# A layer norm's root moved to PSUM, and the loads, early transposes and last stores of a graph kernel reordered

## The diff under test

The change does five things.

- The norm's variance, its scratch `y2v` and a copy of the root, `rstd_ps`, lie in the last columns of the PSUM tile `to_cols`. The column operations of a Newton step, one for each tile with the scalar from a column, are replaced by operations over all tiles at once.
- x is loaded in five parts of 4, 4, 8, 8 and 8 blocks, where it had four of 8, and adj's first piece is loaded between the fourth and the fifth.
- VectorE's three early transposes of adj stand before turn 7, rhs 4 and rhs 6, where they stood before turn 5, turn 7 and rhs 5. ScalarE's issues of the first chunk's later quarters each move by one group.
- Seven matmuls with `ones` whose result nobody reads stand at the start of TensorE's program; `ones` is set before `ident`; ScalarE's table load and first tanh stand after the first part of x.
- The last chunk's stores go out by the queues of SyncE and of ScalarE, two quarters each; SyncE had all four.

```diff
-LN_STEPS = 4 + 2 * NEWTON
+LN_STEPS = 4 + 3 * NEWTON
-    EARLY = [("turn", 5), ("turn", 7), ("rhs", 5)]
+    X_PARTS = [4, 4, 8, 8, 8]
+    X_FIRST = 4
+    WARM_UP = 7
+    EARLY = [("turn", 7), ("rhs", 4), ("rhs", 6)]
...
-        var = sb("var", [P, TILES])
         rstd = sb("rstd", [P, TILES])
-        minus_half = sb("minus_half", [P, TILES])
+        y2 = sb("y2", [P, TILES])
...
-        y2v = to_cols[:, CH - TILES:CH]
+        var, y2v, rstd_ps = (to_cols[:, CH - k * TILES:CH - (k - 1) * TILES] for k in (1, 2, 3))
...
# SyncE; ScalarE has the same order of parts
             load_x(0)
...
-            for g in range(1, PIECES):
-                load_x(g)
-            for s in range(PIECES):
+            for part in range(1, X_FIRST):
+                load_x(part)
+            load_piece((0, 0), 0)
+            for part in range(X_FIRST, len(X_PARTS)):
+                load_x(part)
+            for s in range(1, PIECES):
                 load_piece((0, 0), s)
...
                 sp.wait_ge(normed, NORMS - len(PARTS) + k + 1)
-                for q in range(QUARTERS):
+                for q in SP_QUARTERS:
...
# ScalarE
             load_x(0)
+            act.wait_ge(consts, 1)
+            nc.scalar.activation(signs[:, 0:1], ones[:, 0:1], ACT.Tanh)
...
-                    if 0 < g < GROUPS - 1:
-                        load_quarter((0, 0), (g + 1) // 2, ACT_QUARTERS[(g + 1) % 2])
+                    if g >= 2:
+                        load_quarter((0, 0), g // 2, ACT_QUARTERS[g % 2])
...
+            for k, (at, tiles) in enumerate(PARTS):
+                act.wait_ge(normed, NORMS - len(PARTS) + k + 1)
+                for q in ACT_QUARTERS:
+                    act.dma_start(rows_out(rows_of(1, LAST), q)[:, at:at + tiles, :],
+                                  n_rows[SQ * q:SQ * (q + 1), LAST[2], at:at + tiles, :])\
+                        .then_inc(stored[LAST[2]], 16)
...
# VectorE, root()
-                    nc.vector.tensor_scalar(h, mean_var[:, 0:tiles, 1], EPS, -0.5, ALU.add, ALU.mult)
                     nc.vector.tensor_scalar(v, mean_var[:, 0:tiles, 1], EPS, None, ALU.add).then_inc(ln_step, 1)
                     waited(ln_step, base + 3)
-                    nc.vector.tensor_scalar(r.bitcast(i32), v.bitcast(i32), -0.5, float(RSQRT_SEED), ALU.mult, ALU.add)\
-                        .then_inc(ln_step, 1)
+                    for y in (r_ps, r):
+                        ins = nc.vector.tensor_scalar(y.bitcast(i32), v.bitcast(i32), -0.5, float(RSQRT_SEED),
+                                                      ALU.mult, ALU.add)
+                    ins.then_inc(ln_step, 1)
                     for n in range(NEWTON):
-                        waited(ln_step, base + 4 + 2 * n)
-                        for k in range(tiles):
-                            ins = nc.vector.tensor_scalar(y2v[:, k:k + 1], r[:, k:k + 1], r[:, k:k + 1], h[:, k:k + 1],
-                                                          ALU.mult, ALU.mult)
+                        k = base + 4 + 3 * n
+                        waited(ln_step, k)
+                        nc.vector.scalar_tensor_tensor(out=m, in0=r_ps, scalar=-0.5, in1=r, op0=ALU.mult, op1=ALU.mult)\
+                            .then_inc(ln_step, 1)
+                        waited(ln_step, k + 1)
+                        nc.vector.tensor_tensor(t, v, m, ALU.mult).then_inc(ln_step, 1)
+                        waited(ln_step, k + 2)
+                        for y in (r_ps, r)[n // (NEWTON - 1):]:
+                            ins = nc.vector.scalar_tensor_tensor(out=y, in0=t, scalar=1.5, in1=r, op0=ALU.add,
+                                                                 op1=ALU.mult)
                         ins.then_inc(ln_step, 1)
-                        waited(ln_step, base + 5 + 2 * n)
-                        nc.vector.scalar_tensor_tensor(out=r, in0=y2v[:, 0:tiles], scalar=1.5, in1=r,
-                                                       op0=ALU.add, op1=ALU.mult).then_inc(ln_step, 1)
...
# TensorE
+            pe.wait_ge(consts, 1)
+            for _ in range(WARM_UP):
+                nc.tensor.matmul(stage[0][:, 0:P], ones[:], ones[:], start=True, stop=True)
```

More of the change, by code:

```diff
@@ L131, in build @@
         x_blocks = x.rearrange("(s q b j) f -> s q j b f", q=QUARTERS, b=PB, j=SQ)
+        x_starts = [sum(X_PARTS[:k]) for k in range(len(X_PARTS))]
         def quarter_of(s, q):
@@ L144, in rows_out, with x_of, x_in, part_with @@
             return dst.rearrange("(m h i) f -> h i m f", h=2, i=SQ)[half]
[L146 to L150, removed]
+        def x_of(part, q):
+            at = x_starts[part]
+            return x_rows[SQ * q:SQ * (q + 1), at:at + X_PARTS[part], :]
+        def x_in(part, q):
+            span, at = divmod(x_starts[part], PB)
+            return x_blocks[span][q][:, at:at + X_PARTS[part], :]
+        def part_with(block):
+            return max(k for k, at in enumerate(x_starts) if at <= block)
         def half_in(slot, h):
@@ L205, in g_nodes @@
             return t[:, span, e, q, :, :]
-        x_loaded = [sem(f"x_loaded{g}") for g in range(PIECES)]
+        x_loaded = [sem(f"x_loaded{k}") for k in range(len(X_PARTS))]
         proj_loaded = sem("proj_loaded")
@@ L328, in _ @@
         def _(pool):
+            nc.gpsimd.memset(ones[:], 1.0).then_inc(consts, 1)
             nc.gpsimd.memset(ident[:], 0.0).then_inc(zeroed, 1)
-            nc.gpsimd.memset(ones[:], 1.0).then_inc(consts, 1)
             pool.wait_ge(zeroed, 1)
@@ L454, in _ @@
             load_x(0)
+            act.wait_ge(consts, 1)
+            nc.scalar.activation(signs[:, 0:1], ones[:, 0:1], ACT.Tanh)
             act.dma_start(w_pg[:, 1, :], w_gcn).then_inc(gcn_loaded, 16)
             act.dma_start(b_col[:, 1:2], b_gcn.rearrange("(p a) -> p a", a=1)).then_inc(gcn_loaded, 16)
-            for g in range(1, PIECES):
-                load_x(g)
+            for part in range(1, X_FIRST):
+                load_x(part)
             load_piece((0, 0), 0)
-            act.wait_ge(consts, 2)
-            nc.scalar.activation(signs[:, 0:1], ones[:, 0:1], ACT.Tanh)
+            for part in range(X_FIRST, len(X_PARTS)):
+                load_x(part)
             act.wait_ge(proj_loaded, 32)
@@ L576, in norm @@
             def norm(base, src, dst, tiles, waited):
-                v, h, r = var[:, 0:tiles], minus_half[:, 0:tiles], rstd[:, 0:tiles]
+                v, m, t, r, r_ps = (a[:, 0:tiles] for a in (var, y2, y2v, rstd, rstd_ps))
                 def stats():
@@ L845, in _ @@
                 if kind == "turn":
-                    pe.wait_ge(x_loaded[g * TILES // PB], 16 * QUARTERS)
+                    pe.wait_ge(x_loaded[part_with(g * TILES)], 16 * QUARTERS)
                     for k in range(TILES):
```

## The computation

```python
def _layernorm(x, axis=-1, eps=1e-05):
    m = jnp.mean(x, axis=axis, keepdims=True)
    v = jnp.var(x, axis=axis, keepdims=True)
    return (x - m) / jnp.sqrt(v + eps)

# layer 0 (h = x)
sim = jnp.tanh(adj * adj)
filt = sim * (adj > 0)
# new_adj keeps the 350 largest of each row of filt; all of them where fewer are not zero
h2 = jnp.tanh(h @ W_proj + b_proj)
feat = relu(new_adj @ (h2 @ W_gcn) + b_gcn)
x = _layernorm(x + feat)

# layer 1 (feats = x)
pos = (adj > 0) @ feats
neg = (adj < 0) @ feats
node = concatenate([pos, neg], 1) @ node_weight + node_bias * diagonal(adj)
edge = (adj @ feats) @ edge_weight + edge_bias * diagonal(adj)
x = _layernorm(x + node + edge)
```

## Baseline

| | |
|---|---|
| time, median of 3 (lowest, highest) | 645.9 us (645.73, 647.39) |
| the profiled execution's own time | 645.48 us |
| span of the profiled execution | 643.7 us |
| TensorE busy with matmuls (PE) | 606.1 us, 94% |
| VectorE busy (DVE) | 512.4 us, 80% |
| ScalarE busy (ACT) | 415.0 us, 64% |
| GpSimd busy (POOL) | 186.6 us, 29% |
| DMA, mean rate over the span | 203 GB/s |

### Its profile

One profiled execution on the slowest core, in us unless ns is written; L12 is line 12 of the kernel. 1 busy time (PEld: TensorE's weight loads), 2 busy tenths in 40 slices (PEclk: granted clock), 3 DMA queues, 4 the chain that ended last, 5 costly groups with the idle time before them and its releaser, 6 DMA issues.

```text
span 643.7 us, 5717 instructions
## 1 busy us (share of the span) xinstructions
PE 606.1 (94%) x1952; PEld 339.2 (53%) x1952; DVE 512.4 (80%) x759; ACT 415.0 (64%) x293; POOL 186.6 (29%) x79
## 2 busy tenths in 40 slices
PE   6699989898898989899999999999999999999993
PEld 4444434343343434355565565655655655657993
DVE  2676979797979797999679689788697796897845
ACT  2387475758585858445888486594774884865840
POOL 0387595959595959500000000000000000000000
PEclk9899989999999999999999999999999999999997
DMA  9999989899999995012988668498498495684000
GB/s 248 346 344 336 299 207 307 221 308 231 297 247 298 252 286 103 1 55 81 254 241 239 192 187 226 128 254 214 128 247 230 129 254 156 186 226 127 1 17 18
DMA packets 141118, 130.66 MB, mean 203 GB/s; under 512 B 9379, under 2 KB 141094, under 8 KB 141094
## 3 DMA queue, kind: packets, MB, share of 16 engines
q1 hardware_dynamic: 75270, 66.35, 37.7%
q10 hardware_dynamic: 65824, 64.04, 36.4%
HBM read 128.27 MB, written 2.10 MB: 203 GB/s over the span
## 4 chain that ended last, share of the span: by engine, by line
PE 67%; DVE 20%; POOL 6%; DMA 2%; ACT 2%; issue 1%; ACTq 1%; DVEq 0%
PE acc L894 32%; PE acc L885 11%; DVE a_cols L561 10%; PE stage L896 9%; PE stage L895 9%; POOL a_cols L345 5%; DVE to_cols L599 3%; DVE minus_half L591 3%; PE stage L894 2%; DMA a_rows<-in_adj_dram 2%; ACT a_cols L506 2%; PE to_rows L904 1%; DVE bn L582 1%; PE to_rows L905 1%; DVE x_rows L609 1%
## 5 line engine op out<-in xcount | busy, mean ns | idle before, releaser
L561 DVE STREAM_TRANSPOSE a_cols<-a_rows 128x2048 f32<-128x2048 f32 x128 | 294.0, 2305 | 84.5 <-PE stage L896 45.1
L894 PE MATMUL acc<-a_cols,x_rows 128*128 128x512 f32 (+1 forms) x512 | 248.1, 565 | 0.0
L885 PE MATMUL acc<-a_cols,rhs 128*128 128x512 f32 x512 | 226.2, 599 | 16.6 <-ACT a_cols L506 15.9
L895 PE MATMUL stage<-masks,x_hi 128*128 128x512 f32 (+1 forms) x288 | 208.5, 724 | 0.0
L345 POOL TENSOR_TENSOR a_cols<-a_cols 128x1536 f32<-128x1536 f32 x64 | 175.1, 2745 | 87.3 <-DVE a_cols L561 86.7
L885 PEld LDWEIGHTS acc<-a_cols,rhs 128*128 128x128 f32 x512 | 95.8, 191 | 141.3 <-issue 112.2
L506 ACT ACTIVATE a_cols<-a_cols 128x2048 f32<-128x2048 f32 x64 | 122.3, 1911 | 51.5 <-POOL a_cols L345 51.1
L522 ACT ACTIVATE a_rows<-a_rows 128x4096 f32<-128x4096 f32 x32 | 116.0, 3623 | 33.8 <-DVE a_cols L561 19.5
L525 ACT ACTIVATE a_rows<-a_rows 128x4096 f32<-128x4096 f32 x32 | 115.9, 3623 | 1.0
L896 PE MATMUL stage<-masks,x_lo 128*128 128x512 f32 (+1 forms) x288 | 106.7, 370 | 0.0
L894 PEld LDWEIGHTS acc<-a_cols,x_rows 128*128 128x128 f32 x512 | 94.0, 189 | 20.1 <-issue 0.5
(11 more groups left out here) (80 smaller groups left out, 215.6 us busy)
## 6 DMA issues: line engine op xcount, KB each, us to landing
a_rows<-in_adj_dram SPq DMA_DIRECT2D x120, 512.0 KB, 9.0
a_rows<-in_adj_dram ACTq DMA_DIRECT2D x120, 512.0 KB, 10.0
out_dram<-n_rows SPq DMA_DIRECT2D x28, 64.0 KB, 8.4
x_rows<-in_x_dram SPq DMA_DIRECT2D x8, 128.0 KB, 4.1
x_rows<-in_x_dram ACTq DMA_DIRECT2D x8, 128.0 KB, 5.1
diag<-in_adj_dram SPq DMA_DIRECT2D x16, 1.0 KB
out_dram<-n_rows SPq DMA_DIRECT2D x8, 32.0 KB, 1.6
w_pne<-n_L_gnn_node_weight_dram SPq DMA_DIRECT2D x1, 128.0 KB
```

The costliest lines, as they stand in the source:

```text
L561: nc.vector.transpose(half_out(hs), half_in(s, h % HALVES)).then_inc(turned[layer], 1)
L885: last = nc.tensor.matmul(acc[parity][:], rhs[:, b, :], a_cols[:, h % HSLOTS, k, :], start=(b == 0), stop=(b == BLOCKS - 1))
L894: nc.tensor.matmul(sums, x_rows[:, b, :], cols, start=(b == 0), stop=(b == BLOCKS - 1))
L895: nc.tensor.matmul(sums_m, x1_hi[:, b, :], mask, start=(b == 0), stop=False)
```

## Forecast, written ahead of the run

Layer 0's four-engine loop of 30.75 us would shrink to 27.3, leaving TensorE's 28.2 us a chunk as the limit. 645.9 - 15 (layer 0) - 0.6 (head) - 0.9 (stores) = 629.4; predicted 629.5 us, range 626 to 636.

## Measured

Change in run time: -3.7%.

| | before | after |
|---|---|---|
| time, median | 646.03 us (645.73 to 647.39, 4 runs) | 622.04 us (620.81 to 622.85, 4 runs) |
| ratio to before | | 0.9625, 95% interval 0.9609 to 0.9642 |
| span of the profiled execution | 643.7 us | 620.5 us |

The kernel is 24.0 us faster, and the profiled spans differ by 23.2 us.

The account below looks back on a forecast made before the run.

Parts of the forecast that it names:

- The main cause: Layer 0's 30.75 us loop: line 591 waits for GpSimd's square; operands in PSUM remove about 2.4 us.
- A reason that proved less than it seemed: Layer 0's norm: line 603, which reads PSUM, is never held, offered beside the reading that line 591 is.
- The layer 0 term: Layer 0: 2.5 us from each of six chunks, an estimate of 15 us, nearly all of TensorE's waiting.
- The forecast's own loop of 27.3 us: Layer 0: the loop shrinks by 3.4 us to 27.3, below TensorE's own 28.2 us a chunk.
- The step from 1.06 to 0.7 us: Layer 0's root: three or four short operations replace each step's column operations and the one behind, saving another 1.0 us.
- The head: Before layer 0: adj's first piece comes some 1.5 us earlier, but turn 6 needs late x; 0.6 us gained.
- The seven unused matmuls: In the head: the warming matmuls end before the wait for adj's first piece and give nothing.
- The last stores: At the end: two issues on either queue replace four on one, 0.9 us less.
- Layer 1: Layer 1: TensorE's products follow each other without a wait, so nothing spared on VectorE counts.
- The way it could have ended slower: Line 591's wait passes to the next operation and late x delays the first product 3 us or more: about 648 us; slower 0.03.

## Looking back

### Why the prediction was right in its mechanism and wrong in its size

**The main cause, right.** The kernel is 24.0 us faster mainly because a loop through all engines in layer 0, which TensorE had to wait for, became shorter than TensorE's own work: 30.75 us a chunk became 27.91. With the new root alone in the kernel before, the time was 624.3 us against 646.2; with all of the change but the root it was 644.3. The larger part of the root's gain is a hold. One small VectorE operation, `tensor_scalar` on 4 columns with input and output in SBUF, stood still for 2.55 us in each of seven chunks until GpSimd's 2.75 us square was over; with its output in PSUM it takes 0.17 us. With the new root but its tiles in SBUF the operation was held for 2.56 us again, and the kernel took 634.5 us. With the old root and only two of its tiles moved to PSUM it took 627.6. A fifth run shows whom it waited for: with the old root untouched and only GpSimd's square beside it cut to 4 columns, the operation took 0.17 us and the kernel 628.8 us against 647.3. The Trainium skill, page "SBUF — State Buffer", section "Who interferes with whom", states that VectorE in a 2-port mode, which `tensor_scalar` can enter, and GpSimd exclude each other for a whole instruction, and that the one that issues first keeps the ports. The traces agree with that rule: the square began at 194.73 us, the held operation at 194.94, and both ended at 197.5. The Trainium skill, page "VectorE: DVE Perf Modes", section "Why PSUM operands drop a tier", states that an operand in PSUM rules the 2-port mode out, with which the 0.17 us beside a running square agrees. That VectorE was in that mode no trace here names.

**A reason that proved less than it seemed.** The forecast took it as support that line 603, the operation that ends each Newton step and reads PSUM, was never held. In the kernel before GpSimd was idle whenever that line ran in layer 0 (in the chunk shown from 197.48 to 203.26 us), so it could not have been held in any place. The runs settle it: with two tiles moved, the same operation took 0.16 us at 186.52, beside a square that ran from 184.96 to 187.71 us.

**The layer 0 term, the step that failed.** The forecast took 15 us: 2.5 us from each of six chunks, nearly all of the 15.9 us that TensorE's waits summed up to. Measured from trace to trace it is 21.0 us in chunks 1 to 7. Three things made the forecast too small.

- Seven chunks carry a norm of the chunk before, not six.
- TensorE's own work in a chunk was put too high, at 28.2 us (64 products of 0.43 us and 0.9 us for four transposes, which in fact add up to 28.4). The transposes take 0.44 us behind running matmuls, and the chunk 27.91 us. So a chunk gives 30.75 - 27.91 = 2.84 us, and seven give 19.9.
- TensorE's waits are not all that its stops cost. Of the 2.84 us a chunk, 2.27 were waits (2.03 and 0.24). In the kernel after, a product takes 0.429 us in an unbroken row (27.47 / 64). By that, the 40, 16 and 8 products of a chunk of before would take 17.17, 6.87 and 3.43 us; with the two stops between them they took 17.33, 7.17 and 3.54. That is the other 0.57 us, some 0.28 for each stop.

The remaining 1.1 us of the 21.0 lie in chunk 1 of before, which took 1.5 us more than the next ones, less 0.4 because layer 0 ends ahead of a stop. About 0.4 of the 1.5 is a longer wait (2.47 us in place of 2.03). The other 1.1 is the clock: from 84 to 86 us it was granted at 0.50, the level of 1.2 GHz, and then rose to 1.00, that of 2.4 GHz. A wait does not bring this by itself. All of the change but the root, in its traced run, had a wait of 2.48 us in the same place and a clock of 1.00, and from there to the next transposes it took 10.96 us in place of 12.05. What does bring it stays open.

With these the sum is 21.0 us in place of 15. The forecast's own loop of 27.3 us already said that TensorE would become the limit in each of these chunks; holding the gain to the sum of the waits is what kept it small.

**The step from 1.06 to 0.7 us, right.** A Newton step over four tiles went from 1.06 to about 0.67 us. With the hold still there, the shorter root took the loop from 30.75 to 29.5 us and the kernel from 644.3 to 634.5. With the hold gone and the long steps kept, the loop stood at 28.40 us, 0.5 above TensorE's work, and the short steps then brought only 3.3 us more (627.6 to 624.3). The two gains do not add up, since TensorE's pace takes over below 27.91.

**The head, right in sign, its term about half of what came.** The forecast was 0.6 us. In the traces the first product with adj starts 2.19 us earlier, and chunk 0 then takes 0.9 us longer, since its first eight products take 3.67 us and TensorE then waits 0.69 us for the next tanh: 1.3 us in all. This second wait does not come in each execution: the traced run of all but the root has the same head and lacks it. The forecast saw that the transposes of x's group 6 would now wait for the late part of x; they do, to 20.02 us, as late as adj's first piece came before (19.91 us). The likely gain is the order on VectorE, where the first copy behind that wait starts at 20.82 us and not, behind an early transpose, at 22.17. No run has that order alone. All parts of the change but the root took 644.3 us against 646.2, and that holds this term and the next. The seven unused matmuls are over by 4.2 us, ahead of that wait, as forecast; what they do by themselves was not tried.

**The last stores, right.** The forecast was 0.9 us. From the last product of layer 1 to the end the trace has 11.3 us before and 10.4 us after. The last four issues take 1.73 us on one queue and 0.85 us on two, 0.9 us less. The split of the stores was not run alone.

**Layer 1, right.** It takes 355.6 us in both traces, although VectorE has about 12 us less to do in it: TensorE never waited there.

**The way it could have ended slower.** It rested on the hold passing to the next operation, and on the late x delaying the first product by 3 us or more. The hold passed on in no kernel with its operands in PSUM, and the first product came 2.19 us earlier.

### What to carry to other kernels

A small VectorE operation that takes many times its neighbours' time, and ends when a GpSimd instruction ends, is waiting and not working; look for it in the timeline, because the busy table counts it as work. Putting its input or its output in PSUM, or moving the GpSimd work out of that moment, gave nearly the same here (627.6 and 628.8 us), and the first costs a few PSUM columns. When a loop through several engines is longer than TensorE's own work, price the gain as the loop's time less that work, times the number of rounds. The sum of TensorE's waits is too small, as each stop here cost some 0.28 us more than its wait. And an operation that was never held beside an idle GpSimd shows nothing.

### What the runs showed that was not expected

- The hold is choosy. A transpose from SBUF to SBUF beside a running square was not held: in the kernel before it ran from 192.34 to 194.65 us at its usual 2.31 us, while GpSimd's square ran from 190.92 to 193.67.

```profile
190.92 2.75 POOL L345 TENSOR_TENSOR a_cols<-a_cols 128x1536 f32<-128x1536 f32 x1
```

```profile
192.34 2.31 DVE L561 STREAM_TRANSPOSE a_cols<-a_rows 128x2048 f32<-128x2048 f32 x1
```

- It seems to go both ways. Where layer 1 begins, a mask that is made from SBUF to SBUF while the last square runs (to 271.03 us) takes 1.68 us in place of 1.23, and the GpSimd instruction that starts during the mask takes 2.26 us in place of 1.28. The same pair shows in the traces of all seven kernels; no run took it apart.

```profile
270.43 1.68 DVE L687 TENSOR_SCALAR masks<-a_cols 128x2048 fp32r<-128x2048 f32 x1
274.36 1.23 DVE L687 TENSOR_SCALAR masks<-a_cols 128x2048 fp32r<-128x2048 f32 x1
```

```profile
270.99 2.26 POOL L338 TENSOR_TENSOR x_lo<-x_rows,x_hi 128x512 fp32r<-128x512 f32 x1
```

- The first small `tensor_scalar` bore the whole hold, and the ones behind it, in SBUF as well, took 0.16 us, because GpSimd itself waited for VectorE's next transpose. In the run with two tiles moved to PSUM each operation of the old root has at least one operand there. Whether moving one tile would have done, or would have passed the hold to the next operation, was not tried.
- Operations that write PSUM cost nothing more at this size: 0.17 us on 4 columns, as in SBUF.
